# Four-layer graph network over a dense adjacency: the order of the row products in the third layer, and the homes of their stripes

### What is the reference?

```python
x = _layernorm(x + _L0_gnn_ref(x, adj, U, w_scale))   # Ws = 0.5*(W + W^T), K = Ws*sigmoid(U U^T), normalised; K @ x
x = _layernorm(x + _L1_gnn_ref(x, adj, nodemask, ...))  # three times relu(adj @ (h @ W + b)), then @ Wout + bout
x = _layernorm(x + _L2_gnn_ref(x, adj, l2w, l2b))
x = _layernorm(x + _L3_gnn_ref(x, adj, nodemask, ...))  # (adj @ x + x) @ weight, batch statistics at the end

def _L2_gnn_ref(input, adj, weight, bias):
    support = jnp.einsum('bnf,fo->bno', input, weight)
    out = jnp.einsum('bmn,bmo->bno', adj, support)    # adj transposed: summed over its rows m
    return out + bias
```

### Which lines change?

The second aggregate's last bank runs without row products between its steps; all sixteen follow it, the projections of its last two column groups standing after its eighth step and after product 0. `ht`, free once the last projection has read it, becomes a sixth home (5), and the homes of stripes 6 to 13 are dealt out anew, with the waits of their loads (`L2_BEFORE`: the load of a stripe waits for the product named). `xs` with `y` now takes two stripes, 2 and 6, so the residual sum on POOL, which is written into `xs`, waits for seven products instead of three. The next graph's first loads wait for eleven products instead of fourteen; they stand behind the load of stripe 15, which waits for thirteen.

```diff
-        l2_in = sems("l2_in", RING + 1)
+        l2_in = sems("l2_in", RING + 2)
...
-            + ((xs32, y[:, :]),)
-        L2_HOME = (0, 1, 4, 2, 0, 1, 2, 0, 3, 1, 2, 0, 3, 1, 2, 3)
+            + ((xs32, y[:, :]), (ht[:, 0:HC2], ht[:, HC2:N]))
+        L2_HOME = (0, 1, 4, 2, 0, 1, 4, 2, 3, 5, 0, 2, 3, 5, 2, 3)
         L2_TURN = tuple(L2_HOME[:i].count(h) for i, h in enumerate(L2_HOME))
-        L2_BEFORE = {4: 0, 5: 1, 6: 3, 7: 4, 9: 5, 10: 6, 11: 7, 12: 8, 13: 9, 14: 10, 15: 12}
+        L2_BEFORE = {4: 0, 5: 1, 6: 2, 7: 3, 10: 4, 11: 7, 12: 8, 13: 9, 14: 11, 15: 12}
...
-        OPEN_L2 = RING
+        OPEN_L2 = 7
...
-                if home < RING:
-                    whole = (row_flat, col_flat, k_slot[:, 0, :], k_slot[:, 1, :])[home]
+                if home != RING:
+                    whole = (row_flat, col_flat, k_slot[:, 0, :], k_slot[:, 1, :], None, ht[:, :])[home]
                     sp.dma_start(whole, src).then_inc(l2_in[home], 16)
...
-                sp.wait_ge(l2_used, b * T - 2 + OPEN_L2)
+                sp.wait_ge(l2_used, b * T - 5 + OPEN_L2)
...
                     elif i == 8:
                         sp.wait_ge(agg, aggs(b, 2, Q))
+                    elif i == 9:
+                        sp.wait_ge(proj, b * 2 * EPI + 4 + OPEN)
...
-                if home < RING:
-                    pe.wait_ge(l2_in[home], (b * L2_HOME.count(home) + L2_TURN[i] + 1) * 16)
-                else:
-                    pe.wait_ge(l2_in[home], (b + 1) * 32)
+                loads = 1 if home != RING else 2
+                pe.wait_ge(l2_in[home], (b * L2_HOME.count(home) + L2_TURN[i] + 1) * 16 * loads)
...
-                for i, (lo, hi) in enumerate(((0, 3), (3, 6), (6, 9), (9, 12), (12, T))):
-                    aggregate_part(b, 2, 3, lo, hi)
-                    if i == 0:
-                        pe.wait_ge(e_x, b * 2 * EPI + 2 + 1)
-                    row_product(b, i)
-                    if i in (1, 4):
-                        c = 2 + i // 4
-                        pe.wait_ge(relu, (b * LAYERS + 2) * Q + c + 1)
-                        project(1, wouts[:, :], c)
-                for i in range(5, T):
+                aggregate_part(b, 2, 3, 0, HALF)
+                pe.wait_ge(relu, (b * LAYERS + 2) * Q + 3)
+                project(1, wouts[:, :], 2)
+                aggregate_part(b, 2, 3, HALF, T)
+                pe.wait_ge(e_x, b * 2 * EPI + 2 + 1)
+                row_product(b, 0)
+                pe.wait_ge(relu, (b * LAYERS + 2) * Q + 4)
+                project(1, wouts[:, :], 3)
+                for i in range(1, T):
                     if i == HALF:
                         pe.wait_ge(e_x, b * 2 * EPI + 2 + 2)
                     row_product(b, i)
...
-                    pool.wait_ge(l2_used, b * T + 3 + OPEN_L2)
+                    pool.wait_ge(l2_used, b * T + 7 + OPEN_L2)
```

### What does the profiler show before the change?

One profiled execution on the slowest core, in us unless ns is written; L12 is line 12 of the kernel. 1 busy time (PEld: TensorE's weight loads), 2 busy tenths in 40 slices (PEclk: granted clock), 3 DMA queues, 4 the chain that ended last, 5 costly groups with the idle time before them and its releaser, 6 DMA issues.

```text
span 2471.3 us, 41602 instructions
## 1 busy us (share of the span) xinstructions
PE 2170.7 (88%) x12788; PEld 990.4 (40%) x12788; DVE 1299.2 (53%) x2629; ACT 946.7 (38%) x1959; POOL 607.9 (25%) x596
## 2 busy tenths in 40 slices
PE   4889899998999989998999989999899989999810
PEld 2345344443445334443444434453344534454300
DVE  6940188313972169511893139721695118921179
ACT  5830177102751057410771127510573117710111
POOL 2410044101440024200441014400242004410055
PEclk9999999999999999999999999999999999999955
DMA  8920688017951389216880179513891168801431
GB/s 225 322 87 18 250 276 275 26 52 286 303 177 43 138 279 305 79 43 245 268 287 27 51 290 300 177 43 148 280 308 64 43 249 277 274 26 51 179 144 68
DMA packets 336873, 431.58 MB, mean 175 GB/s; under 512 B 17138, under 2 KB 280308, under 8 KB 321268
## 3 DMA queue, kind: packets, MB, share of 16 engines
q1 hardware_dynamic: 334048, 420.31, 51.0%
q10 hardware_dynamic: 2708, 9.44, 1.2%
HBM read 417.11 MB, written 12.58 MB: 174 GB/s over the span
## 4 chain that ended last, share of the span: by engine, by line
PE 71%; DMA 11%; DVE 8%; issue 6%; ACT 2%; POOL 1%; SPq 0%; ACTq 0%; DVEq 0%; POOLq 0%
PE acc L523 13%; PE side L415 9%; PE acc L478 9%; PE acc L479 9%; PE acc L480 9%; PE acc L426 8%; DMA pair<-adj 7%; PE acc L543 5%; DMA col_ring<-adj 4%; PE side L418 3%; PE side L468 2%; DVE at L940 1%; PE side L448 1%; ACT gate L726 1%; PE side L433 1%
## 5 line engine op out<-in xcount | busy, mean ns | idle before, releaser
L1339 POOL TENSOR_TENSOR pair<-pair,gate 128x512 f32<-128x512 f32 x256 | 326.0, 1273 | 672.4 <-DVE pair L939 644.7
L415 PE MATMUL side<-ident,col_ring 128*128 128x128 f32 x2048 | 339.8, 289 | 101.5 <-DVE at L940 35.4
L523 PE MATMUL acc<-at,xs 128*64 128x512 f16 x3072 | 392.0, 395 | 26.4 <-DVE xs L1048 23.4
L478 PE MATMUL acc<-at,pair 128*128 128x512 f16 (+1 forms) x1024 | 388.5, 379 | 0.0
L480 PE MATMUL acc<-at,pair 128*128 128x512 f16 (+1 forms) x1024 | 388.1, 379 | 0.0
L479 PE MATMUL acc<-at,pair 128*128 128x512 f16 (+1 forms) x1024 | 388.1, 379 | 0.0
L723 ACT ACTIVATE at<-side 128x512 f32 (+1 forms) x512 | 305.9, 598 | 202.0 <-PE side L415 170.1
L415 PEld LDWEIGHTS side<-ident,col_ring 128*128 128x128 f32 x2048 | 218.6, 142 | 393.2 <-issue 204.1
L940 DVE TENSOR_TENSOR at<-side,at 128x512 f32 (+1 forms) x512 | 349.3, 682 | 0.0
L726 ACT ACTIVATE gate<-side 128x512 f32<-128x512 f32 x512 | 305.0, 596 | 0.1
L426 PE MATMUL acc<-pair,v 128*64 128x512 f32 x1024 | 273.1, 617 | 6.1 <-POOL v L1352 6.1
(11 more groups left out here) (154 smaller groups left out, 2046.0 us busy)
## 6 DMA issues: line engine op xcount, KB each, us to landing
col_ring<-adj SPq DMA_DIRECT2D x512, 256.0 KB, 5.1
row_ring<-adj SPq DMA_DIRECT2D x128, 512.0 KB, 5.7
ht<-adj SPq DMA_DIRECT2D x128, 512.0 KB, 5.6
pair<-adj SPq DMA_DIRECT2D x56, 1024.0 KB, 6.8
row_ring<-adj SPq DMA_DIRECT2D x32, 1024.0 KB, 4.9
col_ring<-adj SPq DMA_DIRECT2D x32, 1024.0 KB, 7.0
y<-x_in SPq DMA_DIRECT2D x8, 512.0 KB, 4.3
xs<-adj SPq DMA_DIRECT2D x8, 512.0 KB, 3.8
```

The lines of the kernel that those rows point to most:

```text
L415: mm = nc.tensor.transpose(turn[:, q % 2, t * P:(t + 1) * P], col_ring[:, q, t, :], ident[:, :])
L478: nc.tensor.matmul(out_c, hi, at_q(0, j, c), start=start, stop=False)
L523: mm = nc.tensor.matmul(acc[g * C:(g + 1) * C, home, :], xs[:, i, part_ * C:(part_ + 1) * C], at[:, h, i, c:c + W], start=(first and n == ...
L1339: nc.gpsimd.tensor_tensor(k, k, gate[:, 0, :], ALU.mult).then_inc(k_done[q], 1)
```

### How long did it take before?

| what | value |
|---|---|
| measured time, median of 3 (lowest to highest) | 2464.05 us (2462.31 to 2469.86) |
| profiled execution: its own time, its span | 2473.12 us, 2471.3 us |
| busy share of the span: TensorE (PE), DVE, ACT, POOL | 88%, 53%, 38%, 25% |
| chain that ended last: PE, DMA, DVE, issue | 71%, 11%, 8%, 6% |
| within that chain: DMA into `pair`, DMA into `col_ring`, row products (line 543) | 7%, 4%, 5% |
| row products' idle time before them on PE, by home: `pair`, `col_ring`, `row_ring` | 33.1, 8.7, 7.6 us |
| mean granted TensorE clock | 0.966 |

### Faster or slower?

The edit cost 0.54% of the run time.

The changed kernel takes 2485.68 us (median of 8 runs, 2477.66 to 2489.76); the kernel before, with five more runs than in the table above, 2471.48 us (8 runs, 2462.31 to 2475.49). The ratio is 1.0054, 95% interval 1.0037 to 1.0071: slower, by 13 us by the ratio and 14 us by the medians.

The account below looks back on a forecast made before the run. The DMA reloading stripes, not TensorE, was taken to bound layer 2's end: first landing 558.4, eleven at 2.5 us, 1 us for next loads, product 15's 1.9 us. Taking 1.9 us gain a graph, 15 us in all, gave 2449 us, range 2433 to 2465.

Parts of the forecast that it names:

- The aggregate's end 7.9 us sooner: End of layer 2's aggregate: four products of 1.9 us with their switches leave it, so it ends at about 551.5, not 559.43.
- The first reload issued behind product 0 and landed 4.9 us later: Start of the reload stream behind the aggregate: first load issued at 553.5, landing at 558.4.
- The eleven others at 2.5 us each: Rest of the reload stream: eleven loads follow at 2.5 us each, the last landing at 585.9.
- The sum without hoped-for savings: Stage end of layer 2 without better overlap of the first loads: 588.8 us, a gain of 1.2 us.
- The 1 us for the next graph's loads: End of the reload stream: the next graph's loads right behind it cost about 1 us, giving 586.9.
- six homes keep two to five loads under way: Reload stream: six homes hold two to five loads under way while the others follow at 2.5 us each.
- the forecast gain: Layer 2's stage end: 1.9 us a graph, 15 us over eight graphs; faster had a chance of 0.71.
- All of the stage's change would be found at the end: Behind the last product: everything follows it, so all of the 1.9 us a graph is on the path.
- The way named as the strongest to a slower kernel: Reload stream not staying full: one 4 us gap a graph costs 17 us, giving 2481 us; slower 0.14.

### Why was the prediction wrong?

Forecast was a gain of 15 us; the change cost about 13 us. The main cause is the order: with all sixteen row products behind the aggregate no reload can start while the aggregate runs, and the reloads, not TensorE, set the end of the stage. With the new homes and the old order the kernel took 2453.76 us, ratio 0.9906; the same homes with the new order have 1.0054; the new order with the old homes has 1.0034. The second cause is where order and homes together put the one reload that goes in two halves, stripe 6 into `xs` and `y` (home 4): with that home loaded in one piece, the changed kernel had 1.0012, which can't be told from 1.

When each stripe's reload had landed, us from the graph's first projection by `wouts`, median of eight graphs:

| stripe | 4 | 5 | 6 | 7 | 8 | 10 | 13 | 14 | 15 |
|---|---|---|---|---|---|---|---|---|---|
| before | 15.7 | 19.8 | 28.6 | 33.1 | 35.6 | 41.9 | 49.4 | 51.9 | 54.4 |
| changed | 24.9 | 28.1 | 32.8 | 35.3 | 37.8 | 42.9 | 50.4 | 53.6 | 56.1 |
| changed, `xs` with `y` loaded in one piece | 24.9 | 28.3 | 31.5 | 34.0 | 36.5 | 42.0 | 49.8 | 52.2 | 55.3 |
| new order, old homes | 25.0 | 28.0 | 31.6 | 35.2 | 37.7 | 43.1 | 50.6 | 53.0 | 56.3 |
| old order, new homes | 16.8 | 19.8 | 25.0 | 28.6 | 31.2 | 38.0 | 45.6 | 48.8 | 51.5 |

Point by point:

- The aggregate's end 7.9 us sooner: right. It comes at 18.3 us instead of 26.3. But these 8 us were TensorE's, and TensorE was not what the stage waited for.
- The first reload issued behind product 0 and landed 4.9 us later: right, 4.7 us (issued at 20.2, landed at 24.9).
- The eleven others at 2.5 us each, with 1 us on top for the next graph's loads: this is the step that failed. They took 31.5 us in the mean instead of 27.5 + 1, 3 us more. The sum without hoped-for savings gave a gain of 1.2 us a graph; 3 us more make it a loss of 1.8, and 2.1 was measured. Stripes 7, 8, 9, 11, 12 and 13 did follow at 2.5 us. Stripe 5 came 3.15 us behind stripe 4, stripe 6 came 4.60, stripe 10 came 2.98, stripe 14 came 3.28; against 2.49 that is 0.7 + 2.1 + 0.5 + 0.8 = 4.1 us. The rate of a full queue was put on a queue that was not yet full, or had run low again: the three first reloads are issued one by one, each behind its product, and the profile shows 260 to 329 GB/s in these 12 us of the second graph against 426 later. The 0.5 us at stripe 10 are no cost of the change; the kernel before has 1.2 us there.
- The 1 us for the next graph's loads was wrong, though a loss of about that size stands nearby by chance: stripe 15, beside which they run, comes 2.54 us behind stripe 14, so they cost less than 0.1 us. Late is stripe 14, by 0.8 us in the mean (up to 1.7 in one graph, not at all in another). Its load waits for product 11 and is issued 6.0 us before it lands, when hardly more than stripe 13 is left to come. That is the new deal of the homes: with the old homes, where it waits for product 10, stripe 14 comes 2.47 us behind stripe 13 in either order, and with the new homes and the old order 3.24. The deal was read for how many loads it keeps under way, not for when each may be issued.
- That six homes keep two to five loads under way does not hold at the start: from 20.2 to 23.2 us there is one. The sixth home helps with the old order, where the new homes gain 0.94%. With the new order it is filled when the queue is behind anyway. Two loads could have gone sooner: that of stripe 8 waits only for the aggregate's end (18.3 us) and that of stripe 9 only for the last projection, behind product 0, but in the one queue both stand behind stripes 4 to 7, and are issued at 27.2 and 27.8 us. A deal that issues them first was not run.
- The comparison that would have warned: what has landed at the same moment. At 28.6 us the kernel before has three reloads in, the changed one two; a missing one is 2.5 us at the full rate, and the forecast gain was 1.9 us a graph. A margin smaller than one load was called likely at 0.71.
- All of the stage's change would be found at the end: nearly. The stage ended 2.1 us a graph later in the mean, 17 us in eight graphs; of these 2.8 us came back elsewhere in the profiled executions, which differ by 14.2.
- The way named as the strongest to a slower kernel, that the stripes reloaded during the aggregate now wait too and the stream doesn't stay full, is what happened. It was priced at 2481 us, 17 us above the time that the forecast set out from, and the slower outcome had a chance of 0.14. Two such stripes were counted; in the kernel before two land during the aggregate, and a third is under way when it ends (issued at 23.7 us).

That the change costs through the reloads, and not on TensorE itself, is borne out in part by the time with reloads of half the columns (the products then read old data in the other half): old order and homes 0.9785, new order and homes 0.9783. The stage itself still ended 1.6 us later there, at 51.4 against 49.8 us, waiting for loads; so half the bytes took the cost from the total, but not the lateness from the stage. The granted clock, 0.962 against 0.966 in the profiled executions, does not explain the stage's loss: stripe 15 lands 2.0 us later in the mean than before, and the stage ends 2.1 us later, so at most 0.1 us a graph is left for products that ran slowly behind the last load.

The halves of stripe 6 are a cost of place. In one piece it comes 3.06 us behind stripe 5; in two halves, 4.60. With the old order it is issued with no other reload under way, and the same two halves take 5.2 us from issue to landing, where stripe 5, in one piece, takes 4.9. A second stripe cut into halves in the full queue, stripe 9, came 2.55 us behind its forerunner against 2.48 uncut. The Trainium skill, DMA: Bandwidth & Descriptors, section Rules for kernel authors, asks for 128 partitions and at least 1 MiB in a transfer for the most bandwidth. The trace agrees at stripe 6, and differs at stripe 9, where transfers of 512 KB in a full queue lost under 0.1 us. To issue a transfer early, compute, and wait for it late, as the same section of the Trainium skill advises, is what the new order gave up: the old order, on the same homes, issues four reloads during the aggregate and is 1.5% faster.

### What carries over to other kernels?

Where a stage is bounded by a stream of loads into few buffers, the order of the compute work decides when the buffers come free: keep the users of the first buffers early, between other work, even if that lengthens the other work, and count what has landed when the bound begins. Cost the start of such a stream by the latency of single loads and its rest by the full rate, and follow the issue of each load from the wait that frees its buffer; even this is a lower bound (here 28.1 + 2.5 = 30.6 us for stripe 6, which came at 31.5 in one piece and at 32.8 in two). A new buffer and a new order in one change can have opposite signs; time them apart.

### What did the runs show of the hardware?

- In the slow start of stripe 6, in the second graph, the rows of 4 KB took 622, 247, 200 and 167 ns each in the mean of the four microseconds from 561 on the trace's axis, against 159 ns in the steady stream (and 309 ns for rows of 8 KB): the DMA engines are shown as busy, 0.94 at 558 to 562 and 0.91 at 562 to 566, while they move 291 and 329 GB/s. Why halves start slower than one piece was not settled.
- Around stripe 10 the stream lost 0.5 to 1.2 us in the kernel before and after alike (3.64 and 2.98 us instead of 2.49). In the second graph, a single 16 KB packet of the instruction queue, 0.95 and 1.02 us long, fell there. The lateness goes with it: in the kernel before seven graphs have such a packet near the landing of stripe 9, and stripe 10 comes 3.4 to 4.0 us behind; the first graph has none, and 2.48 us. In the changed kernel seven graphs have one too, and in four of them stripe 10 comes 3.2 to 3.8 us behind. No run moved the packet alone, so that it is the cause is not shown.
- After TensorE's wait for stripe 6, 3.0 us in the second graph, the granted clock fell, 0.75 over 566 to 570, in which stretch it stood at the lower level, 1.2 GHz, for part of the time. The product of stripe 6 took 2.75 us in the mean of the graphs instead of 1.89 before. There the reloads behind it were already queued; at the end of the third graph's stage a fall to 0.57 (878 to 882) hit the last two products, and that stage ended latest of all, at 61.0 us; its last load was late as well, at 58.0.
